# Attention scores from stacked split parts of two heads, and a new order of the users of one PSUM bank

## The edit

The four pieces of `qkT` (high and low, q and k) go to a DRAM tensor by four DMAs for each sequence, and nine DMAs bring them back into two tiles. `qstack` holds, for each of eight pairs of heads, three times 32 rows: q high, q high, q low. `kstack` holds k high, k low, k high in the same rows, block-diagonal over the two heads of the pair. A unit of four heads then takes two matmuls of 256 columns where it took three of 512. `qkT` has one buffer where it had two. Bank 5's users get a new order, and the lists of PE, ACT, DVE, POOL and SP are rearranged to it; each list gains one earlier pass (-2).

```diff
-            def kblocks(g, j):
+            def spread(g, j):
...
                 need(sp, qkT_ready, n + 1)
-                for c in range(DC):
-                    need(sp, scores_ready, UNITS * (n - 1) + UNITS // DC * (c + 1))
-                    for h in range(H // DC):
-                        rows = slice(HD * h, HD * (h + 1))
-                        sp.dma_start(kblock[rows, :, c, h, :].bitcast(F32), qkT[rows, j, :, DC + c, :].bitcast(F32)).then_inc(kblock_ready[c], 16)
+                for h in range(ROWSETS):
+                    sp.dma_start(qk_dram[:, j, :, h, :], qkT[h * PAIR:(h + 1) * PAIR].rearrange("r a c t -> r (a c) t").bitcast(F32)).then_inc(halves_stored, 16)
+                need(sp, halves_stored, 16 * ROWSETS * (n + 1))
+                for part, (a, b) in enumerate(PASSES):
+                    at = part * PAIR
+                    q = qk_dram[:, j, 2 * DC * a:2 * DC * a + DC]
+                    sp.dma_start(qstack[at:at + PAIR, j].bitcast(F32), q.rearrange("r c h t -> r (c h) t")).then_inc(stacked[j], 16)
+                    for x in range(2):
+                        rows = slice(x * HD, (x + 1) * HD)
+                        k = qk_dram[rows, j, 2 * DC * b + DC:2 * DC * (b + 1)]
+                        sp.dma_start(kstack[at + x * HD:at + (x + 1) * HD, j, x].bitcast(F32), k.rearrange("r c h t -> r (c h) t")).then_inc(stacked[j], 16)
...
             def scores(g, j, t):
...
-                if t % (UNITS // DC) == 0:
-                    need(pe, kblock_ready[c], 16 * (H // DC) * (n + 1))
+                if t == 0:
+                    need(pe, stacked[j], 16 * STACK_PARTS * (g + 1))
                 pe.matmul(bank[t % 2][:], ident_bf[:], mask[:].rearrange("p h k -> p (h k)"), start=True, stop=False)
-                for k, (a, b) in enumerate(PASSES):
-                    last = pe.matmul(bank[t % 2][:], qkT[:, j, a, c, :], kblock[:, b, c, h0:h0 + HU, :].rearrange("p h k -> p (h k)"),
-                                     start=False, stop=(k == len(PASSES) - 1))
+                for k in range(2):
+                    tile = 2 * t + k
+                    last = pe.matmul(bank[t % 2][:, k * 2 * T:(k + 1) * 2 * T], qstack[:, j, tile, :],
+                                     kstack[:, j, :, tile, :], start=False, stop=(k == 1))
...
# PE, body of a pass
                     if s == 0:
+                        project_v(i, 1)
                         cross_scores(i - 2, 0)
                         cross_values(i - 2, 1, 0)
-                        project_v(i, 1)
+                        for j in range(G):
+                            transpose_xn(i - 3, j)
                     if s == 1:
-                        project_qk(i + 1, 0)
                         transpose_out(i - 1, 1)
                         cross_scores(i - 2, 1)
+                        for j in range(G):
+                            router(i - 3, j)
+                    if s == 2:
                         transpose_cross(i - 2, 0)
-                    if s == 2:
+                        router_T(i - 3)
                         transpose_heads(i - 1, 1)
-                        for j in range(G):
-                            transpose_xn(i - 3, j)
                         cross_weigh(i - 2, 0)
-                        transpose_cross(i - 2, 1)
+                        transpose_qk(i + 1, 0)
                     if s == 3:
                         project_out(i - 1, 1)
-                        transpose_qk(i + 1, 0)
+                        transpose_cross(i - 2, 1)
+                        transpose_mixed(i - 2, 0)
+                        project_qk(i + 1, 1)
+                    if s == 4:
                         cross_weigh(i - 2, 1)
-                        transpose_mixed(i - 2, 0)
-                    if s == 4:
                         project_v(i + 1, 0)
+                        gate(i - 2, 0)
                         transpose_mixed(i - 2, 1)
-                        gate(i - 2, 0)
-                        project_qk(i + 1, 1)
                     if s == 5:
                         transpose_out(i, 0)
-                        gate(i - 2, 1)
                         transpose_x1(i - 1)
                         features(i - 1, 1)
+                        gate(i - 2, 1)
+                        transpose_qk(i + 1, 1)
                     if s == 6:
                         transpose_heads(i, 0)
-                        for j in range(G):
-                            router(i - 3, j)
                         cross_values(i - 1, 0, 1)
                         features(i - 1, 0)
-                        router_T(i - 3)
                     if s == 7:
+                        project_out(i, 0)
                         cross_values(i - 1, 1, 1)
                         cross_values(i - 1, 0, 0)
-                        project_out(i, 0)
-                        transpose_qk(i + 1, 1)
+                        project_qk(i + 2, 0)
...
# ACT, body of a pass: the evacuation of the q/k transposes
                     if s == 3:
+                        qkT_out(i + 1, 0)
+                        mixed_out(i - 2, 0)
...
                     if s == 6:
+                        features_out(i - 1, 1)
+                        qkT_out(i + 1, 1)
...
# DVE, body of a pass
                     if s == 0:
-                        qkT_low(i, 1)
+                        qk_out(i + 1, 0)
                         values_out(i - 2, 0, 0)
+                    if s == 3:
+                        qkT_low(i + 1, 0)
                     if s == 4:
+                        qk_out(i + 1, 1)
                         mixedT_low(i - 2, 0)
+                    if s == 6:
+                        qkT_low(i + 1, 1)
...
```

More of the change, by code:

```diff
@@ L51 @@
 PASSES = ((0, 0), (0, 1), (1, 0))
+TILES = H // 2
+PAIR = 2 * HD
+ROWSETS = P // PAIR
 VW = D + 2
@@ L61, in need, with decoder_attention @@
     engine.wait_ge(semaphore, value)
-def decoder_attention(nc, d, x2_dram, rows_dram, logits_dram, probs):
+def decoder_attention(nc, d, qk_dram, x2_dram, rows_dram, logits_dram, probs):
     with ExitStack() as ctx:
@@ L115, in decoder_attention @@
         roped = sb("roped", [P, 2, 2 * D])
-        qkT = sb("qkT", [P, 2, 2, 2 * DC, T], F32R)
-        kblock = sb("kblock", [P, 2, DC, H // DC, T], F32R)
+        qkT = sb("qkT", [P, 2, 2 * DC, T], F32R)
+        qstack = sb("qstack", [P, 2, TILES, T], F32R)
+        kstack = sb("kstack", [P, 2, 2, TILES, T], F32R)
         v_aug = sb("v_aug", [P, G, H, 2 * HD])
@@ L187, in decoder_attention @@
         qkT_ready = sem("qkT_ready")
-        kblock_ready = [sem(f"kblock_ready{c}") for c in range(DC)]
+        halves_stored = sem("halves_stored")
+        stacked = [sem(f"stacked{j}") for j in range(G)]
         scores_ready = sem("scores_ready")
@@ L275, in decoder_attention @@
         LATER_LOADS = ((bo[:], "bo"), (bxv[:, :, 0:D], "bxv"), (bg[:], "bg"), (nw[:], "nw"), (br[:], "br"), (bx[:], "bx"), (wr[:], "wr"))
-        N_FIXED = 9
+        N_FIXED = 10
         FIRST_PARTS = 2
@@ L305, in decoder_attention @@
         FIRST_FULL, LAST_FULL = 4, NG - 3
-        LAST_PASS = NG + 2
+        FIRST_PASS, LAST_PASS = -2, NG + 2
+        STACK_PARTS = len(PASSES) * 3
         def exists(g):
@@ L311, in passes @@
         def passes(engine, body):
-            for i in range(-1, FIRST_FULL):
+            for i in range(FIRST_PASS, FIRST_FULL):
                 body(i)
@@ L354, in kblocks @@
                 need(sp, qkT_ready, n + 1)
-                for c in range(DC):
-                    need(sp, scores_ready, UNITS * (n - 1) + UNITS // DC * (c + 1))
-                    for h in range(H // DC):
-                        rows = slice(HD * h, HD * (h + 1))
-                        sp.dma_start(kblock[rows, :, c, h, :].bitcast(F32), qkT[rows, j, :, DC + c, :].bitcast(F32)).then_inc(kblock_ready[c], 16)
+                for h in range(ROWSETS):
[9 more added lines that the diff above has]
+                        sp.dma_start(kstack[at + x * HD:at + (x + 1) * HD, j, x].bitcast(F32), k.rearrange("r c h t -> r (c h) t")).then_inc(stacked[j], 16)
             def body(i):
+                if isinstance(i, int) and i < -1:
+                    return
                 back = i - 1 if isinstance(i, int) else sp.snap(i - 1)
-                kblocks(i, 1)
                 if exists(i - 3):
@@ L370, in body @@
                 load_x(sp, i + 2, 0)
+                load_x(sp, i + 2, 1)
                 if exists(i - 1):
@@ L373, in body @@
                     sp.dma_start(cT_raw[:], d["cT"][:, :, bass.ts(back, GT)]).then_inc(cT_loaded, 16)
[L374 to L379, removed]
+                spread(i + 1, 0)
                 if exists(i - 3):
@@ L386, in body @@
                         sp.dma_start(rows_dram[:, bass.ts(n, 1), :], row[:, j:j + 1, :]).then_inc(row_stored[j], 16)
+                if exists(i):
+                    need(sp, pre1_ready, G * i)
+                    sp.dma_start(xb[:], d["x"][:, bass.ts(i, G), :]).then_inc(x_loaded, 16)
```

(96 more changed lines are left out.)

2 lines of the change are left out of this document (removed).

## What the kernel has to compute

```python
q = rope(heads(x @ W_q.T + b_q)); k = rope(heads(x @ W_k.T + b_k)); v = heads(x @ W_v.T + b_v)
scores = jnp.einsum('bhtd,bhsd->bhts', q, k)                 # 16 rows of contraction per head
probs = softmax((scores + causal_mask) / sqrt(16))
x = layernorm(x + (probs @ v) @ W_o.T + b_o)
x = layernorm(x + gated_cross_attention(x, ctx))
x = layernorm(x + experts(x))                                # 16 experts, each takes its top 512 tokens
```

## Baseline

| what | value |
|---|---|
| median of 3 executions | 2021.79 us (2018.15 to 2027.05) |
| the profiled execution: its own time, its span | 2026.59 us, 2024.8 us |
| busy over the span: PE, DVE, ACT, POOL | 1705.5, 1472.0, 968.6, 1077.9 us |
| granted TensorE clock from 300 to 1200 us (share of full speed) | 1.00 |
| loads of `xb`, one for each pass, issued from 300 to 1200 us | 22 |
| `kblock` DMAs, 16 KB each, over the whole run; median from issue to landing | 1024; 1.8 us |
| `xT_raw` DMAs, 128 KB each: median from issue to landing | 2.7 us |

### Its profile

How to read it: one execution, slowest core, us unless ns; L and a number is a source line. 1 busy time by engine, 2 the same in 40 slices (tenths; PEclk the granted TensorE clock), 3 DMA queues, 4 the chain that set the end, 5 groups by cost and what they waited for, 6 DMA issues and landing times. The chain is left out here.

```text
span 2024.8 us, 42549 instructions
## 1 busy us (share of the span) xinstructions
PE 1705.5 (84%) x12597; PEld 1421.9 (70%) x12722; DVE 1472.0 (73%) x3489; ACT 968.6 (48%) x2607; POOL 1077.9 (53%) x1468
## 2 busy tenths in 40 slices
PE   5899999999999999999999999961145989999960
PEld 4687877787778777877787777851144878888850
DVE  2567777777777777777777777757894777777745
ACT  1555555555555555555555555530023434433316
POOL 3545555555555555555555555320007888888833
PEclk8999999999999999999999999985577999999985
DMA  3112111111111111111111111100004544444418
GB/s 105 45 32 57 41 44 45 55 41 44 45 55 41 44 45 55 41 44 45 55 41 44 45 55 36 46 28 28 0 3 145 132 122 123 122 128 128 130 23 332
DMA packets 134563, 136.14 MB, mean 67 GB/s; under 512 B 34081, under 2 KB 119969, under 8 KB 128753
## 3 DMA queue, kind: packets, MB, share of 16 engines
q1 hardware_dynamic: 118448, 109.80, 17.8%
q0 software_dynamic: 14336, 17.35, 5.0%
q10 hardware_dynamic: 1728, 8.39, 1.0%
HBM read 83.95 MB, written 34.70 MB: 59 GB/s over the span
## 5 line engine op out<-in xcount | busy, mean ns | idle before, releaser
L891 ACT ACTIVATE probs_a<-bank,nmax 128x128 f32<-128x128 f32 x1024 | 290.3, 371 | 45.7 <-DVE nmax L1116 45.6
L605 PE MATMUL bank<-kblock,qkT 128*128 128x512 f32 x768 | 269.1, 459 | 0.8 <-DMA kblock<-qkT 0.8
L1116 DVE TENSOR_REDUCE nmax<-bank 128x4 f32<-128x512 f32 x256 | 175.3, 685 | 98.7 <-PE bank L605 96.5
L1861 PE MATMUL cbank<-xeT,w 128*128 128x512 f32 x768 | 196.8, 415 | 29.8 <-ACT h_full L1915 24.3
L1915 ACT ACTIVATE h_full<-cbank,b 128x512 f32<-128x512 f32 x128 | 88.1, 688 | 235.9 <-PE cbank L1861 180.4
L1861 PEld LDWEIGHTS cbank<-xeT,w 128*128 128x128 f32 x768 | 150.6, 199 | 71.1 <-ACT h_full L1915 30.5
L1878 PE MATMUL cbank<-w,h 128*128 128x256 f32 x1536 | 184.3, 280 | 0.6 <-DVE h L1959 0.6
L1878 PEld LDWEIGHTS cbank<-w,h 128*128 128x128 f32 x1536 | 181.1, 188 | 1.9 <-DVE h L1959 1.0
L605 PEld LDWEIGHTS bank<-kblock,qkT 128*128 128x128 f32 x768 | 146.4, 191 | 20.6
L620 PE MATMUL bank<-ident,probs_a 128*128 128x128 f32 x1024 | 156.6, 276 | 0.7 <-DVE wxv L1188 0.6
L447 POOL TENSOR_TENSOR by_cos<-qkb,rope_cos 128x512 f32<-128x512 f32 x64 | 81.7, 1276 | 108.3 <-DVE qkb L1092 108.3
(11 more groups left out here) (266 smaller groups left out, 4453.6 us busy)
## 6 DMA issues: line engine op xcount, KB each, us to landing
w_raw<-in_w SPq DMA_DIRECT2D x32, 1024.0 KB
kblock<-qkT SPq DMA_DIRECT2D x1024, 16.0 KB, 1.8
normed_rows<-row SPq DMA_DIRECT2D x64, 136.0 KB, 1.7
xT_raw<-in_xT SPq DMA_DIRECT2D x64, 128.0 KB, 2.7
xb<-in_x SPq DMA_DIRECT2D x32, 256.0 KB, 2.8
cT_raw<-in_cT SPq DMA_DIRECT2D x32, 256.0 KB, 3.2
x_rows<-x SPq DMA_DIRECT2D x64, 128.0 KB, 1.7
total_d<-x_rows SPq DMA_DIRECT2D x6, 1024.0 KB, 15.6
```

What stands on the lines that cost most here:

```text
L605: last = pe.matmul(bank[t % 2][:], qkT[:, j, a, c, :], kblock[:, b, c, h0:h0 + HU, :].rearrange("p h k -> p (h k)"), start=False, stop=(k ...
L891: last = act.activation(probs_a[:, t, h], bank[t % 2][:, h * T:(h + 1) * T], ACT.Exp, bias=nmax[:, UNITS * j + t, h:h + 1])
L1116: dve.tensor_reduce(out=nmax[:, UNITS * j + t], in_=bank[t % 2][:].rearrange("p (h k) -> p h k", h=HU), axis=AX_X, op=ALU.max, negate=True ...
L1861: last = pe.matmul(bank[m % 2][:], w1[:, k, a, c, m * P:(m + 1) * P], xeT[:, b, c, :], start=(s == 0 and c == 0), stop=(s == 2 and c == DC ...
```

## Measured

Faster: a run takes 3.2% less time than it did.

The changed kernel takes 1956.29 us (median of 4 executions, 1955.78 to 1957.23) against 2021.37 us: a ratio of 0.9676, 95% interval 0.9653 to 0.9698. That is 65.1 us less. The profiled execution has a span of 1954.0 us.

A forecast was written before the change was run, and what follows sets the result against it. TensorE was taken to bound the attention stage; 4.1 us a pass off the products, less a 1.5 us chain wait, was put at 2.7 us a pass, 86 us in all, a few us back: 1938 us, range 1888 to 1995.

The forecast's parts named there:

- TensorE bounds the stage: Attention stage, 300 to 1200 us: TensorE busy 869.3 of 900 us, VectorE next at 701.1; TensorE idles about 1.4 us a pass.
- The products fall by 0.51 us a unit, 4.1 us a pass: Score products on TensorE: from 0.75 to 0.24 us a unit, 4.1 us a pass of eight units, 131 us over 32 passes.
- TensorE waits 1.5 us a pass for the chain through DRAM: First sequence's stacked tiles: stores, loads, landings and evacuations take 15.3 us, three slots hide 13.8; TensorE waits 1.5 us a pass.
- The price of 0.93 us for a larger issue: SP's queue: issuing a larger piece costs 0.93 us, a small one 0.64 us.
- Bank 5's order may cost or save a few tenths: New order of bank 5's users: a few tenths of a us, lost or gained.
- The sum: Whole kernel: 2.7 us less a pass, 86 us in all, a few us back for the extra pass, ending at 1938 us.
- The extra pass: Start of the kernel: one more pass there gives a few us of the gain back.
- The other side, 2073 us: Thirteen issues at 0.93 us: chain 19 us, wait 5.2 us a pass, bank 5 loses 0.5; near 2073 us; slower at 0.10.

## Afterwards

### Why the prediction was right, and where a step of it failed

The forecast of 1938 us (1888 to 1995) held: 1956.29 us. The main cause of the gain is the one named, matmul time taken from an engine that leaves little idle. A pass without TensorE's waits falls from 39.13 to 35.60 us. With only the score products shortened in the old kernel (the two with a low part left out) and no other part of the change, the time falls to 1952.94 us, the same as with the whole change within 0.2%; with the products at their old length and the rest of the change kept, it rises to 2047.16 us, 25 us above the kernel before. So the products account for all of the gain.

- *TensorE bounds the stage.* Right. In all seven kernels that were timed, a pass is one of two lengths of TensorE's work, 39.0 to 39.1 us with the long products and 35.3 to 35.9 us with the short ones, plus TensorE's waits of 1.3 to 2.7 us.
- *The products fall by 0.51 us a unit, 4.1 us a pass.* The term was somewhat too large. From the mask's start to the value products a unit fell from 1.00 to 0.54 us, 0.46 us, or 3.7 us a pass; the pass without its waits lost 3.5. The forecast split the 1.00 us into equal quarters and priced the new matmuls like those of a long row of projections (0.12 us each). Together that took off too much; which of the two did, the rows do not tell, because they list the products only 0.03 us after the start of their mask.
- *TensorE waits 1.5 us a pass for the chain through DRAM.* This step failed. The forecast set a chain of 15.3 us against 13.8 us of slots that cover it. In the steady passes no wait for the stacked tiles is listed; the whole run has 3.9 us of them, at the start. Both terms were mis-sized, and either error alone takes nearly all of the wait away. The chain takes about 13 us: from the start of the q/k transposes (423.42 us) to the end of the last load's issue (434.02) it is 10.6 us, and the median landing is 2.6 us. Its thirteen issues, forecast at 8.4 us, took 5.9; transposes and evacuations ahead of them took 2.7 us where 1.5 had been set. The cover is 15.6 us, from the same start to the mask of the scores (438.98). The price of 0.93 us for a larger issue was misread from its row, 1.86 us for two. That stretch holds a wait between the two issues (the second begins at 428.34 us, 1.53 us after the first), and the median of one is 0.34 us in the old kernel's own trace (count, min/median/max ns):

```profile
L386 SPq DMA_DIRECT2D normed_rows<-row x64: 332/342/358, 184.3 to 1371.5; - x64
```

  With four further stores the chain grew by 3.0 us. It then just reached the scores, which bears the two lengths out: TensorE waited for the stacked tiles in 6 of 25 passes, 1.4 us in all, and a pass took 38.20 us for 38.12.
- *Bank 5's order may cost or save a few tenths.* A term put at a few tenths, and the second that was mis-sized: here lay the wait that the chain was given. TensorE's waits grew by 1.20 us a pass, and the largest is a single hand-over: the transposes of xn wait 1.92 us because the evacuation of the v projection stands in VectorE's list behind the cross maxima and the norm's statistics. With that evacuation moved ahead of them the wait is gone and the kernel takes 1924.28 us, 32 us less. The Trainium skill, "Perfetto Trace Analysis", section "Matmuls", says that independent matmul groups should rotate through different PSUM banks, so that one group's evacuation overlaps the next group's matmuls; the 1.92 us agree, as what it cost here to hand one bank from user to user; no run gave one of these users a bank of its own.
- *How much is given back.* The loss is not the new order's alone. In the old kernel with short products the waits rise from 1.32 to 2.70 us a pass, more than in the changed kernel: when TensorE's work in a slot shrinks and VectorE's does not, waits at evacuations take its place. Which of them, the order decides; that some appear, the runs show for both orders.
- *The sum.* 2.7 us a pass and 86 us were forecast; 40.45 - 38.12 = 2.33 us a pass came out, 75 us over 32 passes, 70.8 us between the two profiled spans and 65 us in the medians. The passes before, read as 40.9 us from a count of loads, take 40.45. That the sum is near is in part luck: the product term was 0.6 us a pass too large, and the wait of 1.5 us that was forecast at the chain is 0 there, while 1.20 us appeared at bank 5. The extra pass was to give a few us back; the stretch ahead of the steady passes became 7.0 us shorter (216.0 to 209.0 us), against 9.2 us in the old kernel with short products, which has no extra pass.
- *The other side, 2073 us.* It needed thirteen issues of 0.93 us each, the misread price; they cost half of that. Its loss of 0.5 us a pass on bank 5 did come, and was larger.

What stays open is how much of the last 1.5 us of waits can go. A lighter VectorE list ahead of the q/k evacuation took 7 us more (1917.28 us), with the wait behind it at 0.56 us for 0.82. VectorE is not busy all of that time: with the v evacuation moved ahead it stands idle for about 0.7 us in each pass, until GpSimd has the factor of the two xn products, and the q/k evacuation stands behind these. That evacuation ahead of the products was not tried.

### What to carry to other kernels

When work is taken from the engine that bounds a pipelined stage, split each pass into that engine's work and its waits, and forecast both: the work falls by what the rows say, and the waits at hand-overs can grow, as they did here in both orders, because the engines that evacuate have no less to do in a shorter slot. Where several users share one bank, look where in the evacuating engine's in-order list each evacuation stands, and what the operations ahead of it wait for, not only at its duration: moving one line of such a list was worth half of what the whole rebuild gained. A long chain of transfers cost next to nothing in a steady pass here while it was no longer than the slots that cover it (38.20 us for 38.12 with 3.0 us more of it), but it showed in the first passes (10.9 us later). A row that lists two issues as one stretch can hold a wait between them: read the price of an issue from its own duration.

### What the runs showed of the hardware that was not expected

A VectorE tensor_scalar operation of 16 columns took as little as 0.22 us, and 1.12 us beside a GpSimd tensor operation of 1.28 us, with whose end it ended. The Trainium skill, "SBUF — State Buffer", section "Who interferes with whom", says that VectorE in one of its two-port modes, which tensor_scalar can enter, shares a pair of SBUF ports with GpSimd, and that whoever issues first holds the pair for a whole instruction while the other is fully blocked. These rows agree in their times; in which mode the operations ran, they do not show. Between the changed kernel and the one with the v evacuation ahead, the median of the operation that writes `row` (64 of each) went from 234 to 710 ns, with nothing changed but the order of VectorE's list; that of its twin, which writes `probs`, stayed at 229 ns.

The price of an issue on SP's queue did not go by bytes. Four stores of 128 KB to DRAM took 1.88 us, 0.47 us each, where sixteen copies of 16 KB between SBUF tiles had taken 10.30 us, 0.64 us each; a store of 136 KB to DRAM took 0.34 us in the old kernel. What sets it, the target, the shape or the number of rows, no run shows.
